# Inverse roots of the attention norms as two powers on GpSimd in place of two roots on ScalarE and a reciprocal on VectorE

**Trace summary.** The page is one execution under the profiler, slowest core; times in us unless marked ns, Lnnn a source line. Parts: engine busy times, 40 slices in busy tenths (PEclk is TensorE's granted clock), DMA queues, the critical chain, the costliest instruction groups (busy, mean ns, idle before and its releaser), DMA issues. The chain is left out here.

```text
span 1324.7 us, 26028 instructions
## 1 busy us (share of the span) xinstructions
PE 909.3 (69%) x8625; PEld 650.3 (49%) x8626; DVE 824.1 (62%) x1426; ACT 565.8 (43%) x1000; POOL 454.2 (34%) x385
## 2 busy tenths in 40 slices
PE   7975549348789999524778777787842006999990
PEld 6863234225546666322355455555732004777770
DVE  6967777667744454474388787889457732333335
ACT  2462200435523333144577676875115323444441
POOL 0133229337002222142565454654003371222220
PEclk9995669669989999856598898997875557999995
DMA  8406000216402222325000000000001451212214
GB/s 232 140 11 144 12 0 0 89 71 207 161 18 59 57 59 56 137 95 129 1 2 2 2 1 2 1 2 2 1 29 61 155 191 51 55 53 53 55 41 166
DMA packets 53383, 86.30 MB, mean 65 GB/s; under 512 B 18974, under 2 KB 44034, under 8 KB 50234
## 3 DMA queue, kind: packets, MB, share of 16 engines
q1 hardware_dynamic: 45440, 69.57, 17.7%
q0 software_dynamic: 7584, 15.62, 3.4%
q10 hardware_dynamic: 281, 0.04, 0.0%
HBM read 58.88 MB, written 25.92 MB: 64 GB/s over the span
## 5 line engine op out<-in xcount | busy, mean ns | idle before, releaser
L922 POOL DMA_INDIRECT sums<-f_ys,f_xb x86 | 82.5, 959 | 334.8 <-DVE f_ys L1090 334.8
L1080 DVE TENSOR_TENSOR f_gl<-f_pt,f_gh 128x512 f16<-128x512 f32 (+1 forms) x104 | 82.8, 796 | 118.3 <-ACT f_gh L972 118.3
L1140 PE MATMUL f_py<-f_w,f_gh 128*128 (+1 forms) x1004 | 118.8, 247 | 6.8 <-DVE h L1085 4.7
L1074 DVE SCALAR_TENSOR_TENSOR f_g<-f_ph,f_act 128x512 f32<-128x512 f32 x61 | 42.0, 689 | 97.5 <-ACT f_act L961 97.5
L916 POOL DMA_INDIRECT slots<-f_xr,f_pos x72 | 78.0, 1083 | 56.0 <-DVEq L1052 34.6
L1140 PEld LDWEIGHTS f_py<-f_w,f_gh 128*128 128x128 f16 x1004 | 88.2, 98 | 10.3 <-DVE f_gl L1080 4.9
L1511 POOL TENSOR_TENSOR at_qsl<-at_qs,at_qsh 128x864 f16<-128x864 f32 x32 | 58.3, 1823 | 88.8 <-ACT at_qsh L1400 80.0
L961 ACT ACTIVATE f_act<-f_ph 128x512 f32<-128x512 f32 x61 | 36.4, 597 | 121.8 <-PE f_ph L87 121.4
L1151 PE MATMUL f_pt<-ident,f_g 128*128 128x128 f32 x502 | 72.1, 273 | 12.2 <-DVE f_gl L1080 12.2
L972 ACT ACTIVATE f_gh<-f_pt 128x512 f16<-128x512 f32 (+1 forms) x104 | 71.2, 685 | 14.2 <-PE f_pt L1151 14.2
L1151 PEld LDWEIGHTS f_pt<-ident,f_g 128*128 128x128 f32 x502 | 60.5, 141 | 29.9 <-DVE f_g L1074 14.2
(11 more groups left out here) (365 smaller groups left out, 2907.3 us busy)
## 6 DMA issues: line engine op xcount, KB each, us to landing
f_wst<-in_f_w SPq DMA_DIRECT2D x9, 1408.0 KB, 6.8
f_wst<-in_f_w SPq DMA_DIRECT2D x8, 1344.0 KB, 7.8
pp_x<-in_x SPq DMA_DIRECT2D x18, 480.0 KB, 3.5
f_xb<-slots SPq DMA_DIRECT2D x86, 96.0 KB, 1.9
f_xr<-sums SPq DMA_DIRECT2D x6, 1152.0 KB, 7.6
slots<-fill SPq DMA_DIRECT2D x10, 679.0 KB, 11.5
pp_wl<-in_tok_w SPq DMA_DIRECT2D x5, 720.0 KB, 14.8
f_xb<-slots SPq DMA_DIRECT2D x86, 33.0 KB, 1.9
```

Source lines behind the costliest of these rows:

```text
L922: nc.gpsimd.indirect_dma_start(out=sums, out_offset=bass.IndirectOffsetOnAxis(ap=xb[u][:, ROW + DB - 1:ROW + DB].bitcast(I32), axis=0), in ...
L1080: TT(gl[:, u % 2], pt[:].rearrange("p (m q) -> p m q", m=nm), gh[:, u % 2], ALU.subtract).then_inc(gl_done, 1)
L1140: ins = nc.tensor.matmul(py[:, 0:D], a[:, v, k, :], w[:, e, o + k * D:o + (k + 1) * D], start=(j == 0 and k == 0), stop=(j == 2 and k == n ...
```

**Timings so far.**

| what | value |
|---|---|
| median of 2 runs | 1329.37 us (1328.39 to 1330.34) |
| the profiled execution's own time | 1326.45 us |
| its span, first to last instruction | 1324.7 us |
| granted TensorE clock, mean over the span | 0.829 |
| busy over the span: PE, VectorE, ScalarE, GpSimd | 909.3, 824.1, 565.8, 454.2 us |
| in 680 to 890 us (210 us of attention): PE, VectorE, ScalarE, GpSimd | 166.79, 175.24, 152.72, 119.07 us |

**Reference program.**

```python
# b = 64 images, n = 36 tokens, d = 192, 12 heads of 64
EPS = 1e-08
qkv = x @ w_qkv.T
q, k, v = jnp.split(qkv, 3, axis=-1)
q, k, v = (t.reshape(b, n, h, dh).transpose(0, 2, 1, 3) for t in (q, k, v))
q = q * jax.lax.rsqrt(jnp.linalg.norm(q, axis=1, keepdims=True) + EPS)
k = k * jax.lax.rsqrt(jnp.linalg.norm(k, axis=1, keepdims=True) + EPS)
dots = jnp.einsum('bhid,bhjd->bhij', q, k)
scores = jax.nn.softmax(dots / scale[:, None, None], axis=-1)
out = jnp.einsum('bhij,bhjd->bhid', scores, v)
out = out.transpose(0, 2, 1, 3).reshape(b, n, h * dh)
return out @ w_out.T + b_out
```

**Modification.** The two roots on ScalarE (the second with a bias of 1e-8) and the reciprocal on VectorE go. On GpSimd three instructions over the same 128 x 576 numbers come in, at the end of the list of its iteration: a power of 0.5, an addition of 1e-8, a power of -0.5, each waiting for the one before. The constants are read from a tile of three columns, `halves`, broadcast over the columns.

```diff
@@ attention
-        eps = sb("eps", [P, 1])
+        halves = sb("halves", [P, 3])
@@ scalar
-            def roots(n, u, q):
-
-                if u % GP == GP - 1:
-                    g, v = 2 * q + u // GP, u // GP
-                    act.wait_ge(pq_out, (g + 1) * USES + 1)
-                    nc.scalar.activation(ss[v][:], ss[v][:], ACT.Sqrt).then_inc(root_done, 1)
-                    act.wait_ge(root_done, g + 1)
-                    nc.scalar.activation(ss[v][:], ss[v][:], ACT.Sqrt, bias=eps[:]).then_inc(rn_done, 1)
-
-            act.wait_ge(eps_set, 1)
-            pipelined(act, PAIRS, 2 * GP, ahead(0), ahead(1), (7, roots), (3, scaled_hi), ahead(2),
+            pipelined(act, PAIRS, 2 * GP, ahead(0), ahead(1), (3, scaled_hi), ahead(2),
                       (1, values_hi), ahead(3), (2, exponentials), (1, turned_hi), ahead(4), (0, mixed_hi))
@@ vector
-            nc.vector.memset(eps[:], 1e-8).then_inc(eps_set, 1)
-            def roots(n, u, q):
-                if u % GP == GP - 1:
-                    g, v = 2 * q + u // GP, u // GP
-                    dve.wait_ge(rn_done, g + 1)
-                    nc.vector.reciprocal(ss[v][:], ss[v][:]).then_inc(rn_ready, 1)
-            pipelined(dve, PAIRS, 2 * GP, (3, scale), (2, centre), (7, roots), (1, values_lo), (2, sums), (1, turned_lo), (0, mixed_lo))
+            pipelined(dve, PAIRS, 2 * GP, (3, scale), (2, centre), (1, values_lo), (2, sums), (1, turned_lo), (0, mixed_lo))
@@ gpsimd
+            nc.gpsimd.memset(halves[:, 0:1], 0.5).then_inc(halves_set, 1)
+            nc.gpsimd.memset(halves[:, 1:2], -0.5).then_inc(halves_set, 1)
+            nc.gpsimd.memset(halves[:, 2:3], 1e-8).then_inc(halves_set, 1)
+            pool.wait_ge(halves_set, 3)
+            def roots(n, u, q):
+                if u % GP == GP - 1:
+                    g, v = 2 * q + u // GP, u // GP
+                    pool.wait_ge(pq_out, (g + 1) * USES + 1)
+                    power = lambda k: halves[:, k:k + 1].to_broadcast([P, 2 * GT])
+                    norms = ss[v][:].rearrange("p a n -> p (a n)")
+                    nc.gpsimd.tensor_tensor(norms, norms, power(0), ALU.pow).then_inc(root_done, 1)
+                    pool.wait_ge(root_done, 2 * g + 1)
+                    nc.gpsimd.tensor_tensor(norms, norms, power(2), ALU.add).then_inc(root_done, 1)
+                    pool.wait_ge(root_done, 2 * g + 2)
+                    nc.gpsimd.tensor_tensor(norms, norms, power(1), ALU.pow).then_inc(rn_ready, 1)
-            pipelined(pool, PAIRS, 2 * GP, (3, scaled_lo), (7, ahead), (2, probabilities))
+            pipelined(pool, PAIRS, 2 * GP, (3, scaled_lo), (7, ahead), (2, probabilities), (7, roots))
```

More of the change, by code:

```diff
@@ L1252, in attention @@
         po = pst("po", [P, 512])
-        pq_done, pq_out, sq_done, sq_used, root_done, rn_done, rn_ready = (sem(n) for n in (
-            "pq_done", "pq_out", "sq_done", "sq_used", "root_done", "rn_done", "rn_ready"))
+        pq_done, pq_out, sq_done, sq_used, root_done, rn_ready = (sem(n) for n in (
+            "pq_done", "pq_out", "sq_done", "sq_used", "root_done", "rn_ready"))
         USES = 2 * NM + 2
@@ L1262, in attention @@
             "scaled", "qk_hi", "mx_done", "exp_done", "rs_done", "rs_inv", "prob_done", "v_done", "v_hi", "t_hi", "o_hi"))
-        eps_set, grouped, p_done, p_out, filled = (sem(n) for n in ("eps_set", "grouped", "p_done", "p_out", "filled"))
+        halves_set, grouped, p_done, p_out, filled = (sem(n) for n in ("halves_set", "grouped", "p_done", "p_out", "filled"))
         block = ctx.enter_context(nc.Block())
```

**Estimate beforehand.** VectorE, nearly always busy in attention, would wait for GpSimd's new powers: 13.8 us net per group, times eight is 110 us, on 1329 gives 1439, say 1440 us, range 1340 to 1620.

**Effect.** Slower: a run takes 111.7% more time than it did.

The changed kernel takes 2812.23 us (median of 2 runs, 2809.42 to 2815.04) against 1329.37 us before: a ratio of 2.1174, 95% interval 2.1116 to 2.1232. The range was 1340 to 1620 us.

What follows compares the result with a forecast made beforehand.

Steps and rivals of the forecast that it cites:

- The step that failed: On GpSimd, behind the probabilities: each power over 576 columns guessed at five additions' time, 8 us.
- The addition itself: Between the two powers on GpSimd: 1.6 us over 576 columns, scaled from 0.79 us over 288.
- The order of the work: Attention stage: power, addition, power run behind the probabilities; VectorE's first product of the next group waits, nothing filling the time.
- the chain: GpSimd's power, addition, power in sequence, per group: 8 + 1.6 + 8 = 17.6 us; 4.8 us at an addition's price.
- the same sum: Per group: 17.6 us of GpSimd work ends 15.3 us later than before; less 1.5, 13.8 us, times eight groups.
- the last term of that sum: Attention stage: 1.5 us per group taken off, as other engines run ahead while VectorE waits.
- The credit for the old work: Iteration of the roots: without reciprocal, roots and table loads, VectorE's row sums start 2.7 us earlier per group.
- the next limit: ScalarE's exponential, starting at the old table load's 780.51 and ending about 781.4, keeps the reciprocal's full 3.74 us from being gained.
- The sign of the last term: Attention stage: the 1.5 us per group for engines running ahead was counted as time saved.
- that case: GpSimd powers at an addition's price: 2.5 us late per group, 20 us at most, so 1349 us.
- 2.5 was forecast: Delay of the next group's first VectorE product, in us per group, with powers at an addition's price.

**Why the direction was right and the size wrong.**

**The main cause: one power of GpSimd over 128 x 576 numbers takes 92.2 us, and both powers of each of the eight groups stand in full on the path that sets the end.** Sixteen powers are 1475.2 us, and the profiled span grew by 1488.6 us. With the two powers made additions, and operands, waits and place unchanged, each instruction took 1.15 us and the kernel 1357.3 us; so 1455 of the 1483 us go with the operation. With one power in place of power, addition and power the kernel took 2065.0 us, 747 us less, which is 8 x (92.2 + 1.2). No other place in the order of the work would have hidden powers of this length: they keep GpSimd busy for 1475 us, and in the kernel before all 32 pairs of the attention passed in some 300 us (first products of the iterations at 629 to 923 us).

**The step that failed: the price of a power, put at five additions' time, 8 us.** It was called a guess, since no row of the kernel before had a power on any engine. Measured it is 92.2 us, or 80 additions (92.19 / 1.147 us): 0.160 us per column, where the addition takes 0.0020 us per column. The addition itself was put at 1.6 us for 576 columns, by scaling one over 288, and took 1.15. The cost is the same for exponents of 0.5, -0.5 and -0.25, goes with the columns (46.2 us for 288, 92.2 for 576) and not with the partitions (8 take as long as 128). The Trainium skill, in "GPSIMD Engine Reference", section 3.1 on elementwise work, gives 4497 ns for an addition over 2048 columns, 2.2 ns a column; the trace's additions are near it, at 1147 ns for 576 columns, 2.0 ns. That price belongs to an addition, and the measured power is 80 times as long.

**The order of the work was read rightly.** The prediction said that the chain would start behind the probabilities, and that the first product of the next group would wait for it with nothing to fill the time. The trace shows the probabilities at 845.59 us, the powers at 847.18 and 940.67, and that product at 1032.90 after a wait of 185.97 us. With the measured 92.2 us in the same sum the chain is 92.2 + 1.6 + 92.2 = 186 us and a group is 182.2 us longer, so 1329 + 8 x 182.2 = 2787 us, against 2812 measured. Most of the rest is in the last term of that sum, which takes off 1.5 us per group. Without it the sum adds 8 x 183.7 = 1470 us. In the profiles the first product of the attention starts 177.6 us later (806.92 and not 629.33 us) and the seven later iterations that hold the powers are 182.7 to 184.6 us longer, 1465 us together. The other 23 us come in the iterations behind the powers.

**The credit for the old work was a little too large.** The prediction gave 2.7 us per group for the reciprocal, the roots and two table loads. With all of them left out and nothing in their place the kernel took 1312.1 us, 17 us less than before, 2.1 us per group; in the one iteration that was read closely the row sums of VectorE came 1.7 us earlier. The exponential was taken as the next limit, but it stands behind a copy on ScalarE that waited 2.05 us for TensorE. TensorE was busy for all 8.48 us of that iteration, and for 8.45 of 10.20 us before, so it leaves 1.75 us to gain at most; that it is the limit is read from these rows and no run isolated it. The reciprocal's full 3.74 us were never to be had, as the prediction said.

**The sign of the last term was wrong.** The prediction took off 1.5 us per group, because other engines would run ahead during the wait. Instead the iterations behind a wait are longer. In the changed kernel the three iterations after the powers take 9.45, 11.58 and 10.38 us, together 31.4, where they took 8.24, 9.23 and 9.51, together 27.0, before: 4.4 us more. In four other groups it is 4.2 to 4.5 us, in one 0.7. Windows of the changed kernel, the wait and the three iterations behind it (columns: us, busy us of PE, PEld, DVE, ACT, POOL, granted clock, DMA share, GB/s):

```profile
846.90:1032.90 186.00, 2.35 (x15) 1.25 (x13) 0.03 (x1) 0.80 (x2) 185.81 (x4) 0.52 0.00 0
1032.90:1042.35 9.45, 6.62 (x64) 4.67 (x65) 6.81 (x9) 6.01 (x11) 6.08 (x6) 0.50 0.01 2
1042.35:1053.93 11.58, 10.71 (x126) 6.84 (x126) 7.12 (x10) 7.50 (x17) 6.07 (x7) 0.79 0.00 0
1053.93:1064.31 10.38, 8.28 (x124) 5.54 (x125) 7.51 (x10) 5.62 (x11) 5.93 (x5) 0.84 0.01 2
```

The same three iterations in the one group of the changed kernel where they took only 27.7 us:

```profile
1487.35:1496.39 9.04, 6.05 (x67) 4.15 (x67) 6.81 (x10) 6.33 (x13) 5.65 (x6) 0.61 0.01 2
1496.39:1505.57 9.18, 8.24 (x125) 5.58 (x126) 7.46 (x11) 7.19 (x17) 6.41 (x7) 1.00 0.00 0
1505.57:1515.07 9.50, 7.41 (x143) 5.30 (x143) 7.58 (x10) 5.61 (x11) 6.00 (x5) 1.00 0.01 2
```

TensorE is busy for 2.35 of 186 us and its granted clock falls to 0.52, near the lower of its two levels (1.2 of 2.4 GHz). It is at 0.50 in the first iteration behind the wait, where it was 1.00 before. The Trainium skill says the same in "TensorE: Matmul & The Clock Gate", Part 1: an idle array is at 1.2 GHz. The trace agrees, with 0.52 over the wait and 0.50 behind it. That the slower clock makes these iterations longer is read from the rows and wasn't isolated by a run of its own. VectorE has the same or less to do in them (6.81 against 6.93 us, 7.12 against 7.51), and TensorE is busy longer in the second (10.71 against 8.29). The strongest sign is the last group shown: the same program, behind the same wait of 186 us, takes 9.18 and 9.50 us in the second and third iteration when the clock is back at 1.00, and 11.58 and 10.38 at 0.79 and 0.84. A wait is not the only thing that lowers the clock: with the roots left out and nothing in their place it was 0.68 in the iteration that had held them and 0.81 in the third one behind, which took 10.60 us where it had been 9.51.

**So even powers at an addition's price would have lost.** The prediction allowed 1349 us at most for that case. With additions in their place the kernel took 1357.3 us, ratio 1.0219 (1.0200 to 1.0237). The iteration of the roots grew from 10.20 to 12.42 us, by 2.2 where 2.5 was forecast. That near hit is luck: the chain was 3.4 us and not 4.8, and the credit 1.7 and not 2.7. The three behind a wait of only 3.88 us took 31.5 us in one group and 29.0 in the next, in place of 27.0, with the clock at 0.58 and 0.64 in the first of them. Against the kernel with nothing in place of the roots (1312.1 us) the three additions, 8 x 3.4 = 28 us of work, cost 45 us. So at this place even a cheap chain loses: it stands between the last work of an iteration and the first of the next, and VectorE waits for it, while the reciprocal that it replaced stood in time that was partly lost anyway. No run tried an earlier place for so short a chain.

**What to carry to other kernels.**

When a change brings in an operation that no row of the profile has, its price is the whole forecast: give it a range of a factor of a hundred, not of three, or measure one instruction first. Ask next whether the consumer can do anything while the new chain runs. Here VectorE could not, so a cheaper operation at the same place would still have lost 2%, and the slack on GpSimd (119 of 210 us busy) was of no use. Last, a wait on the main chain can cost more than its length: here 3.4 us of additions cost 5.7 us per group, and by the rows most of the difference lies in the iterations behind the wait, where TensorE's clock is lower.

**What the runs showed of the hardware that was not expected.**

- A power on GpSimd (tensor with broadcast exponent, float32) takes 0.160 us per column (92.2 us for 576), 80 times an addition of the same form (1.147 us for 576 columns). It is the same for 8 partitions as for 128, and over 576 columns for exponents of 0.5, -0.5 and -0.25.
- With additions in place of the powers VectorE waited 3.88 us. TensorE was idle for 4.13 us, where its gap at the same place had been 1.74 us. Its mean granted clock was 0.50 in the 2.9 us behind the gap and 0.64 over the iteration behind the wait (0.58 in the group before), where it had been 1.00.
- Behind the same wait of 186 us the clock was 0.76 to 0.79 in the second iteration of some groups (12.00 and 11.58 us) and 1.00 in that of another (9.18 us), in one execution of one program.
